# Two streams of layer norm, retention and feed-forward on one core: an order of its own for the end of the last time step

### What is the reference?

```python
# x: (8, 1024, 128); two layers, 16 heads of 8, hidden width 512
h = layernorm(x)
for i in range(2):
    q, k, v, xo = split(layer_norm(h, g1[i], b1[i]) @ proj_w[i] + proj_b[i])
    ret = ((q @ k.T) * decay) @ v                  # per head, causal over the length
    h = h + (ret * silu(xo)) @ reto_w[i] + reto_b[i]
    h = h + gelu(layer_norm(h, g2[i], b2[i]) @ ffn1_w[i] + ffn1_b[i]) @ ffn2_w[i] + ffn2_b[i]
x = x + layer_norm(h, lnf_g, lnf_b)                # in the kernel: XO, then Y3, YG, U3
w = (weights >= 0) * 2 - 1
x = x + clip((layernorm(x) @ w.T) * scale + bias, -100, 100)   # U3, then Z4, YB, YC, OUT
```

### Which lines change?

Behind the final time step the three turns of norms and output are replaced by a function `ending` for each engine. `last_of` holds the two turns a and b, the last ones of the two streams. The matmuls of the last feed-forward go by quarters of the hidden width, through all four tiles, with the first pair of tiles in the bank R[1]. The statistics of stream a's last norm stand between the two residual additions of that feed-forward. For stream b the normalising, transposes, copies, product, bias, clip, output and store of the last norm go by halves of two tiles.

```diff
         def run(eng, play):
...
-            play(Turn(last, PHASES), False, False, Turn(last, 3), Turn(last, 2), None)
-            play(Turn(last, PHASES + 1), False, False, None, Turn(last, 3), Turn(last, 2))
-            play(Turn(last, PHASES + 2), False, False, None, None, Turn(last, 3))
...
+            a, b = last_of
+            sp.wait_ge(out_ok, a.group(1, 1))
+            sp.dma_start(out_v[a.stream, STEPS - 1], OUT[a.stream][:, :, :]).then_inc(stored[a.stream], 16)
+            for h in range(TILES // PAIR):
+                sp.wait_ge(out_ok, b.group(1, 1 + h))
+                sp.dma_start(out_v[b.stream, STEPS - 1][:, both(h), :],
+                             OUT[b.stream][:, both(h), :]).then_inc(stored[b.stream], 16)
...
         @block.tensor
+            def ending():
+                a, b = last_of
+                pe.wait_ge(yb_ok, a.group(1, 0))
+                z4_transposes(a)
+                last_product(a)
+                for h in range(TILES // PAIR):
+                    pe.wait_ge(z4_ok, b.group(1, 1 + h))
+                    if h == 0:
+                        pe.wait_ge(res2, b.count(2, 2))
+                    transposes((F2, RET)[h], Z4, range(h * PAIR, (h + 1) * PAIR)).then_inc(z4_tt, 1)
+                for h in range(TILES // PAIR):
+                    pe.wait_ge(z4_tok, b.group(1, 1 + h))
+                    for t in range(h * PAIR, (h + 1) * PAIR):
+                        mm = nc.tensor.matmul(R[h][:, t * P:(t + 1) * P], z4_t[:, t * P:(t + 1) * P], ws[:, :],
+                                              start=True, stop=True, skip_group_check=True)
+                    mm.then_inc(signed, 1)
...
+                def ffn2_by_quarter():
+
+                    for c in range(HC):
+                        pe.wait_ge(gelu_ok, f.count(HC, c + 1))
+                        if c == 0:
+                            pe.wait_ge(z2_lok, f.count(1, 1))
+                        for t in range(TILES):
+                            dst = (R[1], F2)[t // PAIR]
+                            mm = nc.tensor.matmul(dst[:, t * P:(t + 1) * P], hid[:, c, t, :], w2[:, fly, c, :],
+                                                  start=(c == 0 and t % PAIR == 0), stop=(c == HC - 1),
+                                                  skip_group_check=True)
+                            if c == HC - 1 and t % PAIR == PAIR - 1:
+                                mm.then_inc(ffn2_done, 1)
...
-                if has_f:
+                if has_f and has_r:
                     for t in range(TILES):
                         ffn2(t)
+                elif has_f:
+                    ffn2_by_quarter()
...
         @block.scalar
+            def ending():
+                a, b = last_of
+                last_transposed(a)
+                for h in range(TILES // PAIR):
+                    cols = slice(h * PAIR * P, (h + 1) * PAIR * P)
+                    act.wait_ge(z4_tt, b.group(1, 1 + h))
+                    act.wait_ge(signed, a.group(1, 1))
+                    nc.scalar.activation(z4_t[:, cols], (F2, RET)[h][:, cols], ACT.Copy).then_inc(z4_tok, 1)
...
         @block.vector
+            def ending():
+                a, b = last_of
+                final_norm(b)
+                last_normalise(a)
+                final_normalise(b)
+                residual_input(b)
+                last_norm(b)
+                last_bias(a)
+                dve.wait_ge(rs4_ok, b.group(1, 1))
+                dve.wait_ge(z4_tt, a.group(1, 1))
+                for h in range(TILES // PAIR):
+                    normalise(Z4, U3[b.stream], mv4, rs4, range(h * PAIR, (h + 1) * PAIR)).then_inc(z4_ok, 1)
+                output(a)
+                dve.wait_ge(yc_ok, a.group(1, 1))
+                for h in range(TILES // PAIR):
+                    dve.wait_ge(signed, b.group(1, 1 + h))
+                    nc.vector.tensor_tensor(YB[:, both(h), :], by_tile(R[h])[:, both(h), :],
+                                            row[:, ROW_BI, :].unsqueeze(1).to_broadcast([P, PAIR, WIDTH]),
+                                            ALU.add).then_inc(yb_ok, 1)
...
+                    nc.vector.tensor_scalar(YC[:, both(h), :], YB[:, both(h), :], CLIP, -CLIP,
+                                            ALU.min, ALU.max).then_inc(yc_ok, 1)
...
+                    nc.vector.tensor_tensor(OUT[b.stream][:, both(h), :], YC[:, both(h), :],
+                                            U3[b.stream][:, both(h), :], ALU.add).then_inc(out_ok, 1)
...
                     add_feed_forward(0)
+                    if not has_r:
+                        last_norm(fin)
                     add_feed_forward(1)
...
         @block.gpsimd
+                if has_f and not has_r:
+                    inverse_root(rs4[:, :], vv4[:, :], ln4, fin.group(4, 4), rs4_ok)
...
             run(pool, play)
+            b = last_of[1]
+            inverse_root(rs3[:, :], vv3[:, :], ln3, b.group(4, 4), rs3_ok)
+            inverse_root(rs4[:, :], vv4[:, :], ln4, b.group(4, 4), rs4_ok)
```

More of the change, by code:

```diff
@@ L228, in values_of, with both @@
             return vt[part, t, :].rearrange("p (j g e) -> p g j e", j=QUAD, g=QUAD)[:, g, :, :]
+        last_of = [Turn(STEPS - 1, PHASES - STREAMS + s) for s in range(STREAMS)]
+        def both(h):
+            return slice(h * PAIR, (h + 1) * PAIR)
         def run(eng, play):
@@ L278, in _ @@
                     sp.dma_start(out_v[s, i], OUT[s][:, :, :]).then_inc(stored[s], 16)
[L279 to L282, removed]
             for s in range(STREAMS):
-                sp.wait_ge(stored[s], 16 * (STEPS + 1))
+                sp.wait_ge(out_ok, Turn(STEPS - 2, s).group(1, 1))
+                sp.dma_start(out_v[s, STEPS - 2], OUT[s][:, :, :]).then_inc(stored[s], 16)
+            a, b = last_of
[5 more added lines that the diff above has]
+                             OUT[b.stream][:, both(h), :]).then_inc(stored[b.stream], 16)
+            sp.wait_ge(stored[a.stream], 16 * (STEPS + 1))
+            sp.wait_ge(stored[b.stream], 16 * (STEPS + 2))
         @block.tensor
@@ L337, in project, with z4_transposes, last_product @@
                 low_pass(R[n], wp_h[:, r.layer, w], z1_l[:, :]).then_inc(projected, 1)
+            def z4_transposes(tail):
+                pe.wait_ge(z4_ok, tail.group(1, 1))
+                transposes(F[1], Z4).then_inc(z4_tt, 1)
+            def last_product(tail):
+                pe.wait_ge(z4_tok, tail.group(1, 1))
+                for t in range(TILES):
+                    mm = nc.tensor.matmul(F[1][:, t * P:(t + 1) * P], z4_t[:, t * P:(t + 1) * P], ws[:, :],
+                                          start=True, stop=True, skip_group_check=True)
[14 more added lines that the diff above has]
+                        mm = nc.tensor.matmul(R[h][:, t * P:(t + 1) * P], z4_t[:, t * P:(t + 1) * P], ws[:, :],
+                                              start=True, stop=True, skip_group_check=True)
+                    mm.then_inc(signed, 1)
             def play(s, has_r, has_f, fin, lst, tail):
@@ L477, in play @@
                 if tail is not None:
-                    z4_transposes()
+                    z4_transposes(tail)
                 if has_r:
@@ L485, in play @@
                 if tail is not None:
-                    last_product()
+                    last_product(tail)
                 if has_f:
@@ L532, in _ @@
             run(pe, play)
+            ending()
         @block.scalar
@@ L573, in projection, with last_transposed @@
                                      bias=pbias[:, at:at + 1]).then_inc(proj_out, 1)
+            def last_transposed(tail):
+                act.wait_ge(z4_tt, tail.group(1, 1))
+                nc.scalar.activation(z4_t[:, :], F[1][:, :], ACT.Copy).then_inc(z4_tok, 1)
+            def ending():
[6 more added lines that the diff above has]
+                    nc.scalar.activation(z4_t[:, cols], (F2, RET)[h][:, cols], ACT.Copy).then_inc(z4_tok, 1)
             def play(s, has_r, has_f, fin, lst, tail):
@@ L638, in gelu @@
                                          bias=f1bias[:, fly * HC + n:fly * HC + n + 1]).then_inc(gelu_ok, 1)
-                def last_transposed():
-                    act.wait_ge(z4_tt, tail.group(1, 1))
-                    nc.scalar.activation(z4_t[:, :], F[1][:, :], ACT.Copy).then_inc(z4_tok, 1)
                 if has_r:
@@ L647, in play @@
                 if tail is not None:
-                    last_transposed()
+                    last_transposed(tail)
                 if has_r:
@@ L767, in other_biases, with final_norm, final_normalise @@
                                         ALU.mult).then_inc(prep, 1)
+            def final_norm(fin):
+                dve.wait_ge(res2, fin.count(2, 2))
+                statistics(XO[fin.stream], st3, mv3, ln3, lambda k: fin.group(4, k))
+                shifted(vv3[:, :], mv3).then_inc(ln3, 1)
+            def final_normalise(fin):
+                dve.wait_ge(rs3_ok, fin.group(1, 1))
```

(55 more changed lines are left out.)

### What does the profiler show before the change?

The page is one execution under the profiler, slowest core; times in us unless marked ns, Lnnn a source line. Parts: engine busy times, 40 slices in busy tenths (PEclk is TensorE's granted clock), DMA queues, the critical chain, the costliest instruction groups (busy, mean ns, idle before and its releaser), DMA issues.

```text
span 787.5 us, 30920 instructions
## 1 busy us (share of the span) xinstructions
PE 727.2 (92%) x12992; PEld 612.5 (78%) x12992; DVE 607.8 (77%) x2164; ACT 485.7 (62%) x914; POOL 338.6 (43%) x390
## 2 busy tenths in 40 slices
PE   5899999999999999999999999999999999999973
PEld 4778777888877788777788878787888778888862
DVE  5666778787878778797887879788787887878656
ACT  2586666656766556766566666666577665666610
POOL 6432335353534536344462544445263444526241
PEclk9799999999999999999999999999999999999985
DMA  5010000010100101001000101001010010100000
GB/s 163 3 29 3 2 3 3 3 29 3 29 3 2 29 3 30 3 2 30 19 13 2 29 2 29 3 3 30 2 30 2 3 30 2 30 3 16 2 15 27
DMA packets 19465, 13.04 MB, mean 17 GB/s; under 512 B 768, under 2 KB 18560, under 8 KB 19328
## 3 DMA queue, kind: packets, MB, share of 16 engines
q1 hardware_dynamic: 17600, 9.49, 4.2%
q10 hardware_dynamic: 1728, 1.59, 0.6%
HBM read 6.88 MB, written 4.19 MB: 14 GB/s over the span
## 4 chain that ended last, share of the span: by engine, by line
PE 71%; DVE 20%; issue 5%; ACT 3%; DMA 1%; POOL 1%; ACTq 0%; POOLq 0%
PE F L458 15%; PE R L416 15%; PE RET L446 8%; PE F L312 4%; DVE Z L719 4%; PE F L304 3%; PE RET L432 3%; PE F L446 3%; PE F L308 3%; DVE gate L870 2%; PE R L312 2%; PE F L305 2%; PE R L304 2%; PE R L308 2%; PE R L305 2%
## 5 line engine op out<-in xcount | busy, mean ns | idle before, releaser
L1080 POOL TENSOR_TENSOR rs<-vv,power 128x4 f32<-128x4 f32 (+1 forms) x144 | 132.2, 924 | 376.7 <-DVE vv L725 347.8
L883 DVE TENSOR_TENSOR S<-R,con 128x256 f32<-128x256 f32 (+1 forms) x224 | 126.3, 570 | 84.1 <-PE R L416 76.8
L416 PEld LDWEIGHTS R<-qd,kx 32*128 32x128 f32 x4096 | 128.7, 189 | 36.1 <-DVE S L883 18.3
L416 PE MATMUL R<-qd,kx 32*128 32x128 f32 (+3 forms) x4096 | 142.3, 276 | 6.6 <-DVE S L883 5.8
L458 PE MATMUL F<-w,hid 128*128 128x128 f32 x1024 | 122.8, 278 | 0.8 <-ACT hid L637 0.8
L613 ACT ACTIVATE S<-R 128x384 f32<-128x384 f32 x192 | 91.3, 489 | 49.8 <-PE R L416 40.6
L458 PEld LDWEIGHTS F<-w,hid 128*128 128x128 f32 x1024 | 116.7, 192 | 2.7 <-ACT hid L637 1.5
L637 ACT ACTIVATE hid<-F,f1bias 128x512 f32<-128x512 f32 x128 | 83.0, 686 | 25.4 <-PE F L308 25.3
L1076 POOL TENSOR_TENSOR X<-X,row 128x512 f32<-128x512 f32 x64 | 81.6, 1275 | 33.9 <-DVE Z L719 33.9
L572 ACT ACTIVATE v_in<-R,pbias 128x512 f32<-128x512 f32 x32 | 22.1, 690 | 107.5 <-PE R L308 107.5
L304 PE MATMUL F<-z_h,w_h 128*128 128x512 f32 x128 | 57.8, 452 | 27.3 <-DVE state_sum L878 13.7
(11 more groups left out here) (106 smaller groups left out, 1378.2 us busy)
## 6 DMA issues: line engine op xcount, KB each, us to landing
xin<-x_dram SPq DMA_DIRECT2D x16, 256.0 KB, 3.6
out_dram<-OUT SPq DMA_DIRECT2D x16, 256.0 KB, 2.7
w<-ffn_w_dram ACTq DMA_DIRECT2D x2, 512.0 KB, 7.3
wp<-proj_w_dram ACTq DMA_DIRECT2D x1, 512.0 KB, 4.9
row<-rows_dram SPq DMA_DIRECT2D x1, 512.0 KB, 9.5
con<-consts_dram SPq DMA_DIRECT2D x1, 370.0 KB, 5.3
wo_in<-reto_w_dram SPq DMA_DIRECT2D x1, 128.0 KB, 6.2
ws_in<-sign_w_dram SPq DMA_DIRECT2D x1, 64.0 KB, 7.5
```

The costliest lines, as they stand in the source:

```text
L416: mm = nc.tensor.matmul(window(R[g][:, 0:S_TILE], c), kx[quad(g), t * CHUNKS + c, :, :], queries, start=True, stop=True, skip_group_check= ...
L883: nc.vector.tensor_tensor(S[t][:, banks, 0:n], RB[:, banks, 0:n], causal, ALU.mult).then_inc(masked, 1)
L1080: nc.gpsimd.tensor_tensor(dst, src, power[:, 0:dst.shape[1]], ALU.pow).then_inc(done, 1)
```

### How long did it take before?

| what | value |
|---|---|
| device time, median of 3 (lowest to highest) | 788.21 us (786.58 to 789.26) |
| profiled execution, its own time | 789.3 us |
| profiled execution, span | 787.5 us |
| TensorE matmul busy | 727.2 us (92%) |
| VectorE busy | 607.8 us (77%) |
| ScalarE busy | 485.7 us (62%) |
| GpSimd busy | 338.6 us (43%) |
| mean granted TensorE clock | 0.978 |

### What did the forecast say?

The prediction took one dependent chain behind the last feed-forward, with TensorE mostly idle, to bound the kernel. Its terms, -0.8, -0.7, -1.9 and -0.3 us, sum to -3.7, giving 784.5 us, range 783.0 to 787.0.

### What happened to the run time?

Run time stayed within half a per cent, down by 0.43%.

| | before | changed |
|---|---|---|
| device time, median of 17 runs | 788.49 us | 785.22 us |
| lowest to highest | 786.32 to 790.21 us | 783.40 to 788.34 us |
| ratio, 95% interval | | 0.9957, 0.9946 to 0.9968 |
| profiled execution, own time and span | 789.3 and 787.5 us | 784.08 and 782.2 us |

The change makes the kernel faster by 0.43%, about 3.4 us by the ratio; the two medians lie 3.27 us apart.

A forecast was written before the change was run, and what follows sets the result against it.

The forecast's parts named there:

- The feed-forward by quarters: Last feed-forward: the first three quarters need only GELUs already there, filling TensorE's 0.78 us wait; about -0.8 us.
- the moved statistics: Statistics of A's last norm, moved between the two residual additions: still delay B, so counted as nothing.
- The order: B's last norm: A normalised ahead of B's Y3, its product ends earlier, B starts at its root; about -0.7 us.
- The halves: B's last norm to the end of its output: by halves 6.96 us becomes 5.1 with gaps; -1.9 us.
- The store: Last store, after B's output: half as long, an estimated -0.3 us.
- The other side: Last feed-forward: earlier quarters at half clock, 3.84 us becoming 7.7, gain gone, 788.4 us; doubted, no separate chance given.

### Why was the prediction right in sum, and what it did not see?

The forecast was 784.5 us, 3.7 less than before. Measured are 3.4 us less (0.43%, interval 0.32 to 0.54%). A and B are the two streams of the final time step; B ends last. In the profiles the distance from the start of the last GELU to the end of B's output shrank from 21.61 to 18.41 us, and the store behind it from 2.79 to 2.30, together 3.69 us.

The main cause is the work on B by halves: it accounts for 1.47 us between the normalising of B's last norm and the output, and for 0.49 us in the store. With that part of B whole again, one store, and everything else changed, the kernel took 787.39 us, 2.17 above the changed one. The other 1.73 us lie ahead of B's last norm. YG in the table is B's multiplication by the weights of the final norm, VectorE's first operation behind Y3, the normalised values of that norm. A root is the inverse root of a norm's variances, which GpSimd takes from the statistics of VectorE.

| part | forecast | measured |
|---|---|---|
| start of the last GELU to the start of YG | -0.8 | -1.04 |
| from there to the normalising of B's last norm | -0.7 | -0.69 |
| from there to the last output, by halves | -1.9 | -1.47 |
| store in two | -0.3 | -0.49 |
| sum | -3.7 | -3.69 |

That the sums agree to 0.01 us is luck: the first and the last part were forecast too small by 0.24 and 0.19 us, the third too large by 0.43.

**The feed-forward by quarters fills the 0.78 us wait and brings 0.8 us; the moved statistics still delay B and count for nothing: right as a sum, but it did not see that the quarters were not needed.** With the statistics and the order put back and the quarters kept, the second residual addition ended 4.00 us after the start of the last GELU instead of 5.04, and YG started after 8.94 us instead of 9.98. The quarters bring 1.04 us, not 0.8, because the feed-forward not only loses the wait but starts 0.19 us ahead of the last GELU and takes 3.73 us instead of 3.84. Moving the statistics and the order on top leaves YG at 8.94: the second addition ends 1.20 us later (5.20 instead of 4.00), since by quarters the two pairs of tiles are ready only 0.45 us apart, and the stretch from there to YG is 1.20 us shorter (3.74 instead of 4.94). That stretch is shorter only because A's normalising takes the place of the statistics while GpSimd works on B's root (768.21 to 769.24). With the statistics moved but not the order, YG would have started after about 10 us, an estimate from these rows.

What was not seen is that this gain of 1.20 us can be had without its cost. With the feed-forward by tiles again and everything else changed, the first addition ran 1.85 us ahead of the second and the 1.3 us of statistics fitted into that gap: YG started after 8.85 us, and the kernel took 784.74 us, no more than the changed one. So the quarters, and the statistics moved together with the order, are two ways to the same microsecond. They do not add up, because VectorE is the queue in which they meet. With the statistics ahead of both additions, where VectorE is idle, most of both gains came: YG after 8.06 us, 0.88 less than in the changed kernel. This is shown by distances in the trace; the kernel's time, 784.91 us, is too close to 785.22 to show it.

**The order, 0.7 us: right.** With A normalised ahead of B's Y3 the product of A ends at 773.14, before B's root at 774.38, and its bias addition no longer stands between the root and B. With statistics and order put back, B's normalising started 4.73 us after YG instead of 3.98, and the kernel took 786.02 us, 0.8 above the changed one. This kernel undoes the statistics and the order together. Its time up to YG was unchanged, so the 0.75 us is put down to the order, which is argued and not shown: no run has the one without the other.

**The halves, 1.9 us: the mechanism right, the size too large by 0.4.** With B whole the distance from normalising to output was 7.03 us instead of 5.49. The term was taken as if TensorE's product were the last thing that both halves share. They share VectorE too: the product ends at 778.30, but the first half's three VectorE operations occupy VectorE until 778.69 (from 777.56), and only then comes the bias of the second half. The second half's last three operations took 1.21 us (778.69 to 779.90), against 1.88 for all four tiles in the kernel before. The 3.89 us from the normalising to the end of the product and these 1.21 make 5.10, the forecast; the wait of 0.39 us between them makes the 5.49 measured. A half operation is more than half: the clip took 0.29 us for 256 elements against 0.42 for 512, the bias 0.42 against 0.69. "VectorE: DVE Perf Modes" of the Trainium skill, in the section on the fixed extra latency per instruction, has (N+151)/0.96 ns for a float32 addition of N elements, checked there at 512 (0.69 us); an estimate by it for 256 is 0.42 us. Both agree with the trace.

**The store, an estimated 0.3 us: 0.49.** Half the bytes cut the tail from 2.79 to 2.30 us; with one store of all of B it was 2.81.

**The other side, the feed-forward at the half clock: did not come.** The granted clock was 1.00 from 762 to 765 us. In all five profiles of kernels with the quarters each group of two matmuls took 0.45 us, no more than by tiles (3.84 us for 16).

**The two profiled executions differ by 5.3 us, and 1.6 of that is not the change.** Of it 0.45 us lies ahead of the last hidden part and 1.16 us in it, from its first matmul to the last GELU: 6.20 us in the first profile of before, 5.04 in the changed one. The kernel before, profiled again, had 5.05, and two of the changed variants had 3.90, with the same instructions there. It is when TensorE's clock falls and rises again: the matmuls of the hidden part followed one another every 0.43 us at the lower level (1.2 GHz) and every 0.23 us at full clock (2.4 GHz). "TensorE: Matmul & The Clock Gate" of the Trainium skill, in the section on what is actually happening, has it that the point at which the clock changes moves from run to run; the profiles agree that it moves.

### What carries over to other kernels?

Two changes that shorten the same stretch are not to be added up before the queue in which they meet has been walked through: here the producer got a microsecond faster and lost the gap in which its consumer had done other work. Put side work where the engine idles ahead of the wait, not between two pieces that the producer delivers close together, and let other ready work cover the wait from which it was taken. Size a split by halves with the time of a half operation, not with half the time of a whole one, and walk through every engine that takes the halves one after the other, also the last. Measure such small gains by distances inside the trace from a common event, since the whole time scatters by more.

### What did the runs show of the hardware?

- The time of the same instructions differed from execution to execution by up to 2.3 us in one stretch near the end (between 3.90 and 6.20 us in eight profiles). The granted clock of TensorE goes with it: it was 1.00 throughout in one of 3.90, and at 0.51 and then 0.64 in that of 6.20. The distance from the start of the last GELU to the end of the last output was the same within 0.01 us in two profiles of each kernel, 21.61 and 18.41.
- The lower clock in the tail matters only where TensorE is on the chain. The same product of four tiles takes 1.16 us at the full clock and 2.08 at the lower one. With the feed-forward by tiles the clock was still at 1.00 until 772 us and A's transposes took 0.63 instead of 1.09 us. The distance from the last GELU to the end was 18.32 us against 18.41, but these 0.09 us lie ahead of YG already; the faster transposes brought nothing, since B's chain on VectorE sets the end.
- A store of 128 KB took 1.8 us from issue to landing, one of 256 KB 2.3 in the same stretch.
